# Graph attention with 8 heads, and the product that spreads a cycle's two maxima: from VectorE to GpSimd

## The chip, the core and the metric

The kernel runs on one core of a Trainium2 chip. The metric is the device time of one execution in microseconds (us). Before the change it is 3255.47 us, the median of three runs (3254.69 to 3258.14). Engines are named as the profile names them: PE is the matrix engine (TensorE; PEld are its weight loads), DVE is VectorE, ACT is ScalarE, POOL is GpSimd, and SP issues most of the DMAs. POOL issues DMAs too.

## The reference

Two layers of a graph network over 4096 nodes of 512 features, both with the same adjacency matrix.

```python
def _L0_gnn_ref(x1, x2, v, adj):          # 8 heads of 64 features
    scores = jnp.einsum('hnd,hmd->hnm', q, k)      # q scaled by 1/8
    scores = jnp.where(adj > 0, scores, NEG_FILL)
    attn = jax.nn.softmax(scores, axis=-1)
    out = jnp.einsum('hnm,hmd->hnd', attn, vv)
...
h = jnp.maximum(_layernorm(x), 0.0)
x = x + _L0_gnn_ref(h, L0_gnn_x2, L0_gnn_v, adj)
h = jnp.maximum(_layernorm(x), 0.0)
x = x + _L1_gnn_ref(h, adj, W_nb, b_nb, W_line, b_line, 64)
```

The second layer takes the mean of the first 64 neighbours of each node, and two linear maps with leaky ReLU. The change touches the first layer alone.

## The kernel before

The program runs in stages: `attention_inputs` (layer norm, transposed queries, the first masks), `attention` (the stage of the change), and `aggregate` (the second layer).

**The work of attention.** It goes head by head, and in a head in 16 steps of 256 query rows, 128 steps in all. A step has 8 tiles, of 32 query rows each: a tile lays these 32 rows out four times over the 128 partitions, once for each quarter of the 4096 keys, so that it is 128 partitions by 1024 columns. A cycle handles two tiles; a step has four cycles, and two steps (eight cycles, `CPP`) are a pair, the body of the loops. There are 512 cycles.

**A cycle, engine by engine.** PE makes the scores of both tiles (L371). DVE adds the mask to each tile and keeps each partition's largest value (`masked`, L671; the maxima are `cmax`, written by the accumulator read behind each). A query row lies on four partitions, so its true maximum is the largest of four partial ones. To bring them together, the two maxima of each partition are multiplied by a pattern `own` of 128 x 4 that is 1 in the column of the partition's own quarter and 0 elsewhere. This product, `own_max` (L494), has 8 columns. PE multiplies it by a 0/1 matrix (L450, "columns"), so that every partition sees the four partial maxima of its row; DVE reduces these to the negative maximum `nmax` (L505). ACT takes the exponential with that as the bias (L551) and sums. The rest of the cycle belongs to earlier cycles: DVE turns 32 x 32 blocks of the last cycle's exponentials (L502, twice), PE transposes a quarter of them (L396) and multiplies exponentials by values (L429). Once a step PE also makes the fold (L405) and the row sums (L440).

**What sets the order.** Each engine has its own program, written by hand, in which it goes through the cycles in order; `cycle_at` gives, for a lag, which older cycle an operation belongs to. Engines wait for each other by semaphores alone: `s_msk` counts masked tiles, `s_own_max` the products, `s_col` the columns products, `s_max` the reduced maxima. PE's program ends a cycle with the columns product, which waits for `s_own_max`, and the next cycle's scores stand behind it on the same queue. DVE's order in a cycle is masked, masked, product, transpose, reduce, transpose, and in the first head half a mask conversion (`masks.convert`, L148).

**POOL before.** In the first head it issues the loads of the adjacency rows (`adjacency`, `masks.load`, L139), four DMAs for each mask, into two buffers used in turn; each load waits until the mask two before it has been converted. Then it issues the loads of the next heads' keys and values (`load_head`, L652 and L654), which wait until the head two before is done. SP stores the converted masks, and loads the masks again in later heads.

Of the kernel before, what the change touches and what calls it, by code (L numbers as in the profile page):

```python
# [10 lines left out]
ALU = mybir.AluOpType  # L11
# [3 lines left out]
P = 128  # L15
N = 4096
D = 512
H = 8
DH = D // H
NB = N // P  # L20
RB = 2
ROWS = RB * P
RANGES = 4
# [7 lines left out]
SPH = STEPS // H  # L31
PAIRS = STEPS // 2
CPP = 2 * CYCLES
# [18 lines left out]
MPP = 2 * RB  # L52
PRE_MASKS = MPP - 1
# [4 lines left out]
def ge(eng, sem, value):  # L58

    if not isinstance(value, int) or value > 0:  # L60
        eng.wait_ge(sem, value)


def passed(eng, sem):


    eng.sem_inc(sem, 1)  # L67
# [54 lines left out]
def key_halves(x2t, rows):  # L122

    return x2t[rows, :].rearrange("d (a h c) -> h d a c", a=RANGES, h=2)
# [179 lines left out]
def attention(nc, ctx, c, adj, x2t, v, q_scr, mask_scr, att_scr, layer_1):  # L304
# [3 lines left out]
    def sb(name, shape, dt=F32):  # L308
        return ctx.enter_context(nc.sbuf_tensor(name, shape, dt))
# [4 lines left out]
    def sem(name):  # L314
        return ctx.enter_context(nc.semaphore(name))
# [9 lines left out]
    cmax = sb("cmax", [P, 2, 2])  # L325
    own = sb("own", [P, RANGES])
    own_max = sb("own_max", [P, 2, 2, RANGES])
# [8 lines left out]
    s_qk, s_msk, s_own_max, s_col, s_max, s_exp, s_xt, s_t, s_pt, s_pv, s_o, s_sum, s_fold, s_rden, s_att = (  # L336
        sem(f"s_{n}") for n in ("qk", "masked", "own_max", "columns", "max", "exp", "x_turned", "t", "pt", "pv",
                                "o", "sum", "fold", "rden", "att"))
    s_own = sem("s_own")
# [7 lines left out]
    s_pe_passed, s_dve_passed, s_sp_passed, s_pool_passed = (  # L347
        sem(f"s_{n}_passed") for n in ("pe", "dve", "sp", "pool"))
# [12 lines left out]
    with nc.Block() as block:  # L361
        @block.tensor
        def _(pe):
# [11 lines left out]
            def cycle(p, k, e, head=None):  # L375

                n, s, a, w, there = cycle_at(p, k, 0)
                if there:
                    if w == 0:
                        pe.wait_ge(s_q[a], 32 * p + 32)  # L380
                    if head is not None and k == 0:
                        pe.wait_ge(s_k[e], 32 * head)
                    scores(2 * n, s, a, 2 * w, 0, e)
                u, old, _, v, summed = cycle_at(p, k, SUM_LAG + 1)
                if summed and v == 0:
                    pe.wait_ge(s_rden, old + 1)
# [21 lines left out]
                for w in range(BURSTS):  # L408
# [12 lines left out]
                    for x in range(0, BK, 2):  # L421
                        for half in range(2):
# [3 lines left out]
                            else:  # L426
# [3 lines left out]
                                             moving, start=w == 0 and x == 0, stop=w == BURSTS - 1 and x == BK - 2)  # L430
                    last.then_inc(s_pv, 1)
                _, s, a, w, summing = cycle_at(p, k, SUM_LAG)
                if summing and w == 0:
                    pe.wait_ge(s_exp, TILES * s + TILES)
# [38 lines left out]
        @block.vector  # L473
        def _(dve):
            def cycle(p, k, converting=False):
                n, s, a, w, there = cycle_at(p, k, 0)
                if there:
                    b = w // 2
                    if w % 2 == 0 and converting:
                        dve.wait_ge(masks.s_conv, 2 * (MPP * p + RB * a + b) + 2)  # L480
                    if w % 2 == 0 and not converting:
                        dve.wait_ge(s_mld[RB * a + b], 16 * (p - MASK_PAIRS) + 16)
                    if w == 0:
                        ge(dve, s_pv, BURSTS * (s - 2) + BURSTS - 1)
                    for m in range(2):
                        j = 2 * w + m
                        dve.wait_ge(s_qk, 2 * n + m + 1)
                        passed(dve, s_dve_passed)
                        masked(dve, pr[a][:, j, :], ps[:, m, :, :].rearrange("p h c -> p (h c)"),
                               mask[RB * a + b][:, j % TPB * TW:(j % TPB + 1) * TW], cmax[:, k % 2, m:m + 1])\  # L490
                            .then_inc(s_msk, 1)

                    dve.wait_ge(s_msk, 2 * n + 2)
                    dve.tensor_tensor(own_max[:, k % 2, :, :], cmax[:, k % 2, :].unsqueeze(2).to_broadcast([P, 2, RANGES]),  # L494
                                      own[:, :].unsqueeze(1).to_broadcast([P, 2, RANGES]), ALU.mult)\
                        .then_inc(s_own_max, 1)
                u, _, older, v, before = cycle_at(p, k, 1)
                for m in range(2):
                    if before:
                        columns = pr[older][:, 2 * v + m, 0:XW]  # L500
                        dve.wait_ge(s_exp, 2 * u + m + 1)
                        dve.transpose(columns, columns).then_inc(s_xt, 1)  # L502
                    if there and m == 0:
                        dve.wait_ge(s_col, n + 1)
                        dve.tensor_reduce(nmax[:, k % 2, :],  # L505
                                          ps[:, 1, 0, 0:2 * RANGES].rearrange("p (m r) -> p m r", r=RANGES),
                                          AX.X, ALU.max, negate=True).then_inc(s_max, 1)
                    _, s, a, w, summed = cycle_at(p, k, SUM_LAG)
                    if m == 0 and summed and w == 0:
                        dve.wait_ge(s_sum, s + 1)  # L510
                        ge(dve, s_att, s - 1)
                        dve.reciprocal(rden[:, a, :], ps[:, 1, 0, 2 * RANGES:2 * RANGES + RB]).then_inc(s_rden, 1)  # L512
                t = PRE_MASKS + k // 2
                if converting and (not isinstance(p, int) or MPP * p + t < NB):
                    if not isinstance(p, int) or MPP * p + t >= MPP:
                        dve.wait_ge(s_msk, TPB * (MPP * (p - 1) + t + 1))
                    masks.convert(dve, p, t, k % 2)
            dve.memset(own[:, :], 0.0).then_inc(s_own, 1)
            dve.wait_ge(s_own, 1)
            for r in range(RANGES):  # L520
                dve.memset(own[QT * r:QT * r + QT, r:r + 1], 1.0).then_inc(s_own, 1)
            dve.wait_ge(s_own, 1 + RANGES)
            for p in range(2):
                for k in range(CPP):
                    cycle(p, k, converting=True)
            with dve.Fori(2, MASK_PAIRS - 1) as p:
                for k in range(CPP):
                    cycle(p, k, converting=True)
            for k in range(CPP):
                cycle(MASK_PAIRS - 1, k, converting=True)  # L530
            with dve.Fori(MASK_PAIRS, PAIRS) as p:
                for k in range(CPP):
                    cycle(p, k)
            for k in range(TAIL):
                cycle(PAIRS, k)
# [102 lines left out]
        @block.gpsimd  # L638
        def _(pool):
            def adjacency(t, k):  # L640

                pool.wait_ge(masks.s_conv, 2 * (t - 1))
                passed(pool, s_pool_passed)
                masks.load(pool, adj, t, k)

            def load_head(h, e):

                ge(pool, s_qk, TILES * SPH * (h - 1))
                ge(pool, s_pv, BURSTS * SPH * (h - 1))
                passed(pool, s_pool_passed)  # L650
                for half in range(2):
                    pool.dma_start(c.k_st[e][half * DH:(half + 1) * DH],  # L652
                                   key_halves(x2t, bass.ds(h * DH, DH))[half]).then_inc(s_k[e], 16)
                pool.dma_start(c.v_st[e][:, :, :], v[bass.ds(h, 1)].rearrange("o p t c -> (o p) t c"))\  # L654
                    .then_inc(s_v[e], 16)

            def first_head(j, count=MPP):

                for k in range(count):
                    adjacency(MPP * (j - 1) + PRE_MASKS + 2 + k, PRE_MASKS + k)  # L660

            with pool.Fori(1, SPH // 2 - 1) as j:
                first_head(j)
            first_head(SPH // 2 - 1, NB - MPP * (SPH // 2 - 2) - PRE_MASKS - 2)
            for h in range(1, H):
                load_head(h, h % 2)


def masked(dve, out, scores, mask, top):

    return dve.tensor_tensor_reduce(out=out, in0=scores, in1=mask, scale=1.0, scalar=LOWEST,  # L671
                                    op0=ALU.add, op1=ALU.max, accum_out=top)


def cycle_at(p, k, lag):

    q, w = divmod(k - lag, CYCLES)
    there = not isinstance(p, int) or 0 <= CPP * p + k - lag < CYCLES * STEPS
    return CPP * p + k - lag, 2 * p + q, q % 2, w, there
# [448 lines left out]
```

## Time and profile before

| what | us |
|---|---|
| median of three runs | 3255.47 |
| the profiled execution, its own time | 3258.85 |
| its span | 3257.2 |
| PE busy | 3086.1 (95%) |
| DVE busy | 2936.5 (90%) |
| ACT busy | 1925.1 (59%) |
| POOL busy | 157.2 (5%) |

The span runs from the first to the last instruction of the profiled execution. Attention takes the time from about 106 to 2480 us, its first head until about 400 us. Matmuls are pipelined and their ends are modelled, so two starts that follow each other say more about PE than a busy share. In a timeline row the bracket gives the time that the engine idled before it and who ended this, where the profile shows any.

### The profile page before, as it was taken

What the parts mean: (1) busy time and instruction counts of PE and PEld (TensorE: products, weight loads), DVE (VectorE), ACT (ScalarE), POOL (GpSimd) and SP (SyncE); (2) the same over time, 40 slices, a digit from 0 to 9 for tenths busy, and PEclk for the clock granted to TensorE, in tenths of its full rate; (3) what the DMA queues carried; (4) which work ended last, traced back from release to release, by engine and by line L of the source; (5) the groups of instructions that cost most, each with busy time, mean ns of one, the idle gap of its engine ahead of it and who ended that gap; (6) DMA issues with size and microseconds to landing.
All of it is one profiled execution on the core that took longest, in us unless ns stands there. A gap on an engine that the chain in (4) does not pass through costs nothing. (4 is left out here: it accounts for less than half of the span.)

```text
span 3257.2 us, 89816 instructions
## 1 busy us (share of the span) xinstructions
PE 3086.1 (95%) x33536; PEld 1754.8 (54%) x33536; DVE 2936.5 (90%) x5181; ACT 1925.1 (59%) x3380; POOL 157.2 (5%) x301
## 2 busy tenths in 40 slices
PE   2699999999999999999999999999997997799999
PEld 1344455555555555555555545555554443688887
DVE  3699999999999999999999989999996665999996
ACT  2566666666666666666666666666664222555554
POOL 1122100000000000000000000000000000111110
PEclk9899999999999999999999999999998999899999
DMA  8999953334334333433443343333332343788885
GB/s 219 232 219 222 243 184 128 129 128 155 128 129 154 129 128 129 140 128 129 136 145 126 126 140 130 127 126 127 128 127 68 101 116 83 158 182 179 184 179 124
DMA packets 312650, 477.72 MB, mean 147 GB/s; under 512 B 184384, under 2 KB 225344, under 8 KB 282688
## 3 DMA queue, kind: packets, MB, share of 16 engines
q1 hardware_dynamic: 280000, 389.61, 37.9%
q0 software_dynamic: 31696, 81.81, 13.0%
q8 instruction: 247, 4.05, 0.5%
q10 hardware_dynamic: 688, 2.10, 0.2%
q14 instruction: 19, 0.16, 0.0%
HBM read 406.32 MB, written 67.11 MB: 145 GB/s over the span
## 5 line engine op out<-in xcount | busy, mean ns | idle before, releaser
L551 ACT ACTIVATE pr<-pr,nmax 128x1024 f32<-128x1024 f32 x1024 | 1168.6, 1142 | 645.6 <-DVE nmax L505 642.4
L671 DVE CUSTOM_DVE_ANT_0 pr<-ps,mask 128x1024 f32<-128x1024 f32 x1024 | 1213.3, 1222 | 57.5 <-PE ps L371 43.9
L371 PE MATMUL ps<-k_st,q_st 64*32 64x512 f32 x16384 | 1008.2, 599 | 27.4 <-issue 16.2
L502 DVE STREAM_TRANSPOSE pr<-pr 128x768 f32<-128x768 f32 x1024 | 982.4, 966 | 0.6 <-ACT pr L551 0.6
L429 PE MATMUL po<-pr,v_st 128*64 128x256 f32 x6144 | 741.8, 383 | 0.3 <-DVE rden L512 0.3
L429 PEld LDWEIGHTS po<-pr,v_st 128*64 128x64 f32 x6144 | 407.8, 137 | 210.0 <-issue 43.1
L396 PEld LDWEIGHTS pt<-ident,pr 128*128 128x128 f32 x2048 | 215.6, 141 | 432.4 <-ACT pr L551 425.7
L371 PEld LDWEIGHTS ps<-k_st,q_st 64*32 64x32 f32 x16384 | 271.5, 105 | 311.6 <-issue 264.8
L1083 PE MATMUL p_o<-y_hi,keep_t 128*128 128x512 f32 x1024 | 399.6, 390 | 34.1 <-ACT keep_t L1041 34.1
L1083 PE MATMUL p_o<-y_lo,keep_t 128*128 128x512 f32 x1024 | 399.3, 390 | 0.0
L396 PE MATMUL pt<-ident,pr 128*128 128x128 f32 x2048 | 337.5, 288 | 0.9 <-ACT pt_sb L558 0.9
L996 DVE TENSOR_TENSOR_SCAN keep<-edge 128x4096 bf16<-128x4096 bf16 x32 | 278.1, 8692 | 34.9 <-DMA turned<-keep 15.3
L558 ACT ACTIVATE pt_sb<-pt 128x512 f32<-128x512 f32 x512 | 294.7, 576 | 21.6 <-PE pt L396 21.1
L1041 ACT ACTIVATE keep_t<-turned 128x1024 fp32r<-128x1024 bf16 x128 | 136.1, 1063 | 205.4 <-PE p_o L1083 192.9
L429 PE MATMUL po<-pt_sb,v_st 128*64 128x256 f32 x2048 | 249.8, 386 | 0.0
L1083 PEld LDWEIGHTS p_o<-y_hi,keep_t 128*128 128x128 f32 x1024 | 192.9, 188 | 75.5 <-ACT keep_t L1041 35.3
L894 PE MATMUL pl<-weights,ht 128*128 128x512 f32 x512 | 228.4, 599 | 0.0
L1083 PEld LDWEIGHTS p_o<-y_lo,keep_t 128*128 128x128 f32 x1024 | 192.7, 188 | 40.0
L551 ACT ACTIVATION_READ_ACCUMULATOR pr<-pr,nmax 128x1 f32 x1024 | 190.9, 186 | 0.0
L450 PEld LDWEIGHTS ps<-own_max,side 128*64 128x64 f32 x2048 | 139.9, 136 | 77.0 <-issue 33.1
L429 PEld LDWEIGHTS po<-pt_sb,v_st 128*64 128x64 f32 x2048 | 136.0, 137 | 77.7 <-issue 22.2
L894 PEld LDWEIGHTS pl<-weights,ht 128*128 128x128 f32 x512 | 95.3, 191 | 110.0 <-issue 108.4
(75 smaller groups left out, 1600.9 us busy)
## 6 DMA issues: line engine op xcount, KB each, us to landing
mask<-mask_scr SPq DMA_DIRECT2D x224, 1024.0 KB, 5.0
weights<-in_adj POOLq DMA_DIRECT2D x128, 256.0 KB, 7.8
mask_scr<-mask SPq DMA_DIRECT2D x64, 512.0 KB, 5.3
weights<-mask_scr POOLq DMA_DIRECT2D x128, 256.0 KB, 6.0
q_st<-q_scr SPq DMA_DIRECT2D x256, 64.0 KB, 4.4
xs<-in_x SPq DMA_DIRECT2D x4, 2048.0 KB, 29.3
q_scr<-qt SPq DMA_DIRECT2D x32, 256.0 KB, 7.8
att_scr<-att_sb SPq DMA_DIRECT2D x128, 64.0 KB, 4.6
```

The source lines that it names most:

```text
L371: last = pe.matmul(ps[QT * r:QT * r + QT, m, half, :], q_st[dims, a, QT * j:QT * j + QT], c.k_st[e][dims, r, :], start=True, stop=True)
L396: last = pe.matmul(pt[:, m, y, :], pr[a][:, 2 * w + m, XW + y * P:XW + (y + 1) * P], c.ident[:, :], is_transpose=True, start=True, stop=True)
L429: last = pe.matmul(po[half * DH:(half + 1) * DH, a, 0:ROWS], values[:, BK * w + x + half, :], moving, start=w == 0 and x == 0, stop=w == B ...
L450: last = pe.matmul(ps[half * DH:(half + 1) * DH, 1, 0, 0:2 * RANGES], c.side[:, DH:2 * DH], own_max[:, k % 2, :, :].rearrange("p m r -> p ...
L502: dve.transpose(columns, columns).then_inc(s_xt, 1)
L551: act.activation(pr[a][:, j, :], pr[a][:, j, :], ACT.Exp, bias=nmax[:, (k - 1) % 2, m:m + 1], accum_out=rsum[:, a, j:j + 1]).then_inc(s_ex ...
L558: act.activation(pt_sb[:, a, 2 * w:2 * w + 2, :, :], pt[:, :, :, :], ACT.Copy).then_inc(s_pt, 1)
L671: return dve.tensor_tensor_reduce(out=out, in0=scores, in1=mask, scale=1.0, scalar=LOWEST, op0=ALU.add, op1=ALU.max, accum_out=top)
L894: last = pe.matmul(dst[:, b, :], ht[:, b, k, :], weights[:, n, k, :], start=k == 0, stop=k == KB - 1)
L996: dve.tensor_tensor_scan(keep[:, b, :], edge[b][:, :], edge[b][:, :], -float(KEEP), ALU.add, ALU.min).then_inc(s_seen, 1)
L1041: act.activation(keep_t[:, g % 2], turned[:, g * G:(g + 1) * G, :], ACT.Copy).then_inc(s_kt, 1)
L1083: last = pe.matmul(p_o[:, i, :], keep_t[:, g % 2, m, :], y[:, G * g + m, :], start=(g == 0 and m == 0 and s == 0), stop=(g == NG - 1 and m ...
```

## The change

The product `own_max` is taken out of DVE's program and put into POOL's, with the same operands and the same semaphore signal behind it. POOL now goes through all 512 cycles, and in each waits for both masked tiles. Its DMA issues stand between these products: an adjacency load after the product of every second cycle of the first head, and the keys and values of the next head after the second pair of each head; those of head 1 come before the first cycle.

```diff
-                    dve.wait_ge(s_msk, 2 * n + 2)
-                    dve.tensor_tensor(own_max[:, k % 2, :, :], cmax[:, k % 2, :].unsqueeze(2).to_broadcast([P, 2, RANGES]),
-                                      own[:, :].unsqueeze(1).to_broadcast([P, 2, RANGES]), ALU.mult)\
-                        .then_inc(s_own_max, 1)
...
-            with pool.Fori(1, SPH // 2 - 1) as j:
-                first_head(j)
-            first_head(SPH // 2 - 1, NB - MPP * (SPH // 2 - 2) - PRE_MASKS - 2)
-            for h in range(1, H):
-                load_head(h, h % 2)
+            def cycle(p, k):
...
+                n = CPP * p + k
+                pool.wait_ge(s_msk, 2 * n + 2)
+                passed(pool, s_pool_passed)
+                pool.tensor_tensor(own_max[:, k % 2, :, :], cmax[:, k % 2, :].unsqueeze(2).to_broadcast([P, 2, RANGES]),
+                                   own[:, :].unsqueeze(1).to_broadcast([P, 2, RANGES]), ALU.mult)\
+                    .then_inc(s_own_max, 1)
...
+            def first_pair(p, count=MPP):
...
+                for k in range(CPP):
+                    cycle(p, k)
+                    if k % 2 == 0 and (not isinstance(p, int) or p > 0 or k > 0):
+                        m = (k - 2) // 2 % MPP
+                        q = p if k > 0 else p - 1
+                        t = MPP * q + PRE_MASKS + 2 + m
+                        if not isinstance(t, int) or t < NB:
+                            adjacency(t, PRE_MASKS + m)
...
+            pool.wait_ge(s_own, 1 + RANGES)
+            load_head(1, 1)
...
+            def head(h, loading, e):
+                with pool.Fori(0, 2) as j:
+                    pair(SPH // 2 * h + j)
+                if loading is not None:
+                    load_head(loading, e)
+                with pool.Fori(2, SPH // 2) as j:
+                    pair(SPH // 2 * h + j)
```

DVE's program in the loop over heads 1 to 7, one cycle. Before (L671 is `masked`, as two instructions; `s_masked` is the semaphore `s_msk` of the code, `s_columns` is `s_col`):

```order
L671 ISA pr,cmax<-ps,mask 128x1024 [waits s_qk]
L671 ISA cmax 128x1
L494 TENSOR_TENSOR own_max<-cmax,own 128x8 [waits s_masked]
L502 STREAM_TRANSPOSE pr<-pr 128x768 [waits s_exp]
L504 REGISTER_ALU
L505 TENSOR_REDUCE nmax<-ps 128x2 [waits s_columns]
```

After, where the same lines of code have the numbers 705, 497, 499 and 500:

```order
L705 ISA pr,cmax<-ps,mask 128x1024 [waits s_qk]
L705 ISA cmax 128x1
L497 STREAM_TRANSPOSE pr<-pr 128x768 [waits s_exp]
L499 REGISTER_ALU
L500 TENSOR_REDUCE nmax<-ps 128x2 [waits s_columns]
```

The product and its wait are gone, and the transpose follows the accumulator read; nothing else moved.

POOL's program in the loop of the first head, one adjacency load. Before (`s_conv` counts converted half masks):

```order
L662 ISA
L139 ISA [waits s_conv]
L139 DMA weights<-in_adj 32x4x1024
L139 ISA
L139 DMA weights<-in_adj 32x4x1024
L139 ISA
```

After:

```order
L663 TENSOR_TENSOR own_max<-cmax,own 128x8 [waits s_masked]
L637 ISA
L139 ISA [waits s_conv]
L139 DMA weights<-in_adj 32x4x1024
L139 ISA
L139 DMA weights<-in_adj 32x4x1024
L139 ISA
```

The load now stands behind a product, and so behind the masked tiles of its cycle.

## Rows read from the trace of the kernel before

**Rows 1.** Windows: stretch, its length, busy time by engine, PEclk, DMA share, GB/s.
```profile
110.00:390.00 280.00, 262.06 (x3263) 128.90 (x3253) 271.87 (x515) 167.71 (x311) 60.49 (x111) 0.97 0.99 221
390.00:2430.00 2040.00, 2024.84 (x26712) 1076.82 (x26704) 1973.12 (x3675) 1359.46 (x2560) 10.75 (x18) 1.00 0.40 136
```

**Rows 2.** Timeline, a plain cycle: start, length, engine, line, operation.
```profile
1506.32 1.95 PE L371 MATMUL ps<-k_st,q_st 64*32 64x512 f32 x32
...
1507.67 1.23 DVE L671 CUSTOM_DVE_ANT_0 pr<-ps,mask 128x1024 f32<-128x1024 f32 x1
...
1508.78 1.49 PEld L429 LDWEIGHTS po<-pt_sb,v_st 128*64 128x64 f32 x16 [0.17 <-issue]
...
1509.96 0.08 DVE L671 DVE_READ_ACCUMULATOR2_ANT cmax<- 128x1 f32 x1
1510.08 0.17 DVE L494 TENSOR_TENSOR own_max<-cmax,own 128x8 f32<-128x8 f32 x1
1510.16 0.97 DVE L502 STREAM_TRANSPOSE pr<-pr 128x768 f32<-128x768 f32 x1
1510.36 0.34 PEld L450 LDWEIGHTS ps<-own_max,side 128*64 128x64 f32 x4
...
1510.73 1.95 PE L371 MATMUL ps<-k_st,q_st 64*32 64x512 f32 x32
```

**Rows 3.** Timeline, the fold cycle that follows, and the next two scores.
```profile
1513.42 1.50 PEld L429 LDWEIGHTS po<-pr,v_st 128*64 128x64 f32 x16
...
1514.49 0.17 DVE L494 TENSOR_TENSOR own_max<-cmax,own 128x8 f32<-128x8 f32 x1
...
1514.99 0.36 PEld L450 LDWEIGHTS ps<-own_max,side 128*64 128x64 f32 x4
...
1515.37 1.95 PE L371 MATMUL ps<-k_st,q_st 64*32 64x512 f32 x32
...
1516.72 1.22 DVE L671 CUSTOM_DVE_ANT_0 pr<-ps,mask 128x1024 f32<-128x1024 f32 x1 [0.18 <-PE ps L371]
...
1520.01 1.95 PE L371 MATMUL ps<-k_st,q_st 64*32 64x512 f32 x32
```

**Rows 4.** Timeline, a cycle in the first head.
```profile
250.35 0.17 DVE L494 TENSOR_TENSOR own_max<-cmax,own 128x8 f32<-128x8 f32 x1
...
250.66 0.29 PE L450 MATMUL ps<-own_max,side 128*64 128x8 f32 x4 [0.22 <-DVE own_max L494]
250.90 1.95 PE L371 MATMUL ps<-k_st,q_st 64*32 64x512 f32 x32
...
252.26 0.65 DVE L148 TENSOR_SCALAR mask<-weights 128x2048 bf16<-128x2048 bf16 x1
...
252.83 1.21 DVE L671 CUSTOM_DVE_ANT_0 pr<-ps,mask 128x1024 f32<-128x1024 f32 x1
```

**Rows 5.** Timeline, POOL at the start of the program.
```profile
0.38 0.10 POOL L1118 MEMSET const-float32-0.0<- 128x1 f32 x1 [0.38 <-issue]
...
1.31 0.29 POOL L267 TENSOR_SCALAR_AFFINE_SELECT ident<-ident 128x128 f32<-128x128 f32 x1 [0.23 <-POOL ident L265]
...
7.56 4.14 POOL L279 TENSOR_SCALAR_AFFINE_SELECT side<-side 128x32 f32<-128x32 f32 x12
```

**Rows 6.** Timeline, conversions and adjacency loads.
```profile
62.41 0.69 DVE L148 TENSOR_SCALAR mask<-weights 128x2048 bf16<-128x2048 bf16 x1
63.39 1.62 POOL L139 DMA_DIRECT2D weights<-in_adj  x3 [51.69 <-DVE mask L148]
...
243.85 2.33 POOL L139 DMA_DIRECT2D weights<-in_adj  x4 [8.89 <-DVE mask L148]
...
257.14 0.65 DVE L148 TENSOR_SCALAR mask<-weights 128x2048 bf16<-128x2048 bf16 x1
```

**Rows 7.** DMA issues (last: us to landing), and waits in 110 to 390 us.
```profile
weights<-in_adj POOLq DMA_DIRECT2D x128, 256.0 KB, 7.8
...
DVE mask L148 <- DMA weights<-in_adj: 1.2, 1, 1.2
```

More of the change, by code:

```diff
@@ L660, in first_head, with pair @@
                     adjacency(MPP * (j - 1) + PRE_MASKS + 2 + k, PRE_MASKS + k)
-            with pool.Fori(1, SPH // 2 - 1) as j:
-                first_head(j)
-            first_head(SPH // 2 - 1, NB - MPP * (SPH // 2 - 2) - PRE_MASKS - 2)
-            for h in range(1, H):
-                load_head(h, h % 2)
+            def cycle(p, k):
[5 more added lines that the diff above has]
+                    .then_inc(s_own_max, 1)
+            def pair(p):
+                for k in range(CPP):
+                    cycle(p, k)
+            def first_pair(p, count=MPP):
+                for k in range(CPP):
+                    cycle(p, k)
+                    if k % 2 == 0 and (not isinstance(p, int) or p > 0 or k > 0):
[6 more added lines that the diff above has]
+            load_head(1, 1)
+            for p in range(2):
+                first_pair(p)
+            with pool.Fori(2, SPH // 2 - 1) as p:
+                first_pair(p)
+            first_pair(SPH // 2 - 1)
+            def head(h, loading, e):
[5 more added lines that the diff above has]
+                    pair(SPH // 2 * h + j)
+            with pool.Fori(1, H // 2) as g:
+                head(2 * g - 1, 2 * g, 0)
+                head(2 * g, 2 * g + 1, 1)
+            head(H - 1, None, None)
 def masked(dve, out, scores, mask, top):
```

## The prediction

> **What bounds the kernel now.** The windows come first. Between 390 and 2430 us, which is heads 1 to 7 of the attention, PE is busy 2024.84 of 2040 us and DVE 1973.12; in the first head (110 to 390) DVE is busy 271.87 of 280 and PE 262.06 [rows 1]. Two engines are almost full, and only the timeline tells which one waits for the other. A step of attention has four cycles of two tiles each: two plain ones, one with the fold product (L405) and one with the sum product (L440).
>
> A plain cycle in heads 1 to 7 [rows 2]. PE starts the scores at 1506.32. DVE's first masked operation starts at 1507.67 (1.35 later), and the second one's maximum is out at 1509.96 + 0.08 = 1510.04; call this moment e, 3.72 after the scores began. The own_max product runs on DVE from 1510.08 and is done at 1510.25 (e + 0.21). PE loads the weights of the columns product (L450) at 1510.36, and begins the next scores at 1510.73. The period is 4.41.
>
> Is PE waiting for the product at 1510.36? Its own weight loads before it end at 1508.78 + 1.49 = 1510.27, so 0.09 passes. In the fold cycle own_max is ready at 1514.49 + 0.17 = 1514.66, PE's own weight loads end at 1513.42 + 1.50 = 1514.92, and L450 starts at 1514.99: 0.07 with nothing left to wait for [rows 3]. So in a plain cycle PE is late by 0.02 at most: PE's own work sets the 4.41. In the first head, where PE does sit idle before L450 (0.22, ended by own_max), the product is done at 250.35 + 0.17 = 250.52 and the next scores start at 250.90, 0.38 later [rows 4]. With that, the loop that runs through the product takes 3.72 + 0.21 + 0.38 = 4.31: 0.10 shorter than PE's 4.41.
>
> And DVE? In the fold cycle it idles 0.18, ended by PE's scores, and starts at 1516.72, again 1.35 after the scores (1515.37) [rows 3]; in the plain cycle it starts after the same 1.35 [rows 2]. So it is PE that sets when DVE may begin, in both.
>
> **The change part by part.**
>
> DVE's product goes: one in each of 512 cycles. On DVE's own path it is the 0.20 between the start of the accumulator read (1509.96) and the transpose (1510.16), less the 0.08 that stands between product and transpose: 0.12 a cycle [rows 2]. In heads 1 to 7 it is worth nothing, because the next masked operation starts 1.35 after PE's scores and not when DVE is free; the 0.12 becomes idle time. In the first head DVE has half a mask conversion more in each cycle and starts the masked operation right behind it (252.83, with the scores at 250.90, 1.93 before) [rows 4]; there the 0.12 could count: 64 cycles less the first eight, 56 x 0.12 = 6 us.
>
> GpSimd's product comes in on the loop. Call D the time from e until own_max is there: 0.21 now. The loop becomes 3.72 + D + 0.38 = 4.10 + D, and PE waits as soon as this exceeds 4.41, so from D = 0.31 on. The fold and sum cycles last 4.64 (1510.73 to 1515.37 to 1520.01, [rows 2, 3]); they wait only from D = 0.54. No row shows this operation on GpSimd, so it is bounded. From below: PE's wake of 0.11 (1510.25 to 1510.36) [rows 2] and GpSimd's shortest row, a memset of one column, 0.10 [rows 5]: D = 0.21. From above: GpSimd's wake for a DMA that waits itself, 62.41 + 0.69 = 63.10 to 63.39, 0.29 [rows 6], and the longer of its selects, 0.29 [rows 5]: D = 0.58. The nearest row is the chain of 12 small selects in which each waits for the signal of the one before: 4.14 for twelve, 0.345 each, signal to signal [rows 5]. DVE reacts to its own signal in 0.04 (1510.04 to 1510.08) and PE to DVE's in 0.11 [rows 2], so I add 0.07 because here the signal comes from another engine, and 0.02 because there are two inputs and the end of a chain hides one reaction: D = 0.43. Then a plain cycle takes 4.53, 0.12 more. Heads 1 to 7 have 112 steps with two plain cycles each: 224 x 0.12 = 27 us. Fold and sum cycles: nothing.
>
> One rule gives another value. The Trainium skill, GPSIMD Engine Reference, section Performance versus the Vector engine, puts a two-input operation at about 2.6 clocks an element at 1.2 GHz and at 4497 ns for 2048 elements; that leaves 60 ns of fixed cost, and so, as an estimate from that page, some 80 ns for our 8 elements. No operation in this trace's rows that reads a tensor on GpSimd is that short. By the rule D would be about 0.2 and nothing would be lost in heads 1 to 7.
>
> The adjacency loads of the first head move. Before, GpSimd starts a mask's load as soon as the mask two before it is converted. Now the load stands behind the product of the cycle that follows. That cycle's masked work ends 2.37 after its start (1507.67 to 1510.04, [rows 2]), its start is 0.08 before the conversion's end (252.83 against 252.91, [rows 4]), and D follows, so the load starts 2.29 + 0.43 = 2.7 us later. What covers it: the four parts of the load at 243.85 take 2.33 to issue, the last begins near 245.6 [rows 6], and by the median of 7.8 [rows 7] it lands at 253.4; the conversion that uses it is at 257.14 [rows 6], 3.7 later. But one conversion waited for its load already (1.2 us, [rows 7]), so the cover is between 0 and 3.7, and the DMA engines are 0.99 busy in this stretch [rows 1]. There are two buffers, so a delay enters once per two masks, 14 times in the 28 masks from the fourth on. No cover: 14 x 2.7 = 38 us more. Full cover: the 6 us of DVE are gained. In the middle, with 1.85 of cover: 2.7 + 4 x 0.12 (the DVE time that is no longer there) - 1.85 = 1.3 of stall per two masks, less the 0.48 that DVE saves, 0.85 x 14 = 12 us. I take 12. GpSimd's 2.33 of issuing lies between two products that are about 4.9 apart, and delays none.
>
> The head loads: three issues of some 0.58 each (2.33 for four, [rows 6]), 1.7 us, now between two products 4.4 apart, so hidden unless the loop's own branch costs over 2 us. The first one moves from the end of the first head to its front, where it adds 2 MB to a stretch whose DMA engines are full. I cost both at 0, with -1 to +5 us for them together.
>
> Sum: 27 + 12 = 39 us on the profiled execution of 3258.85 us (its span is 3257.2, with 1.65 around it), which is 3.4 over the median of 3255.47; from the median, 3294 us.
>
> **The rivals.**
>
> A, GpSimd answers fast enough: D at or below 0.31. For it stands the memset row, against it the 0.345 of the selects [rows 5]. Then heads 1 to 7 don't change and the first head alone decides: -6 to +12 us, 3250 to 3267.
>
> B, DVE is the bound: for it, DVE's 97% [rows 1]; against it, the constant 1.35 after PE's scores. If DVE set every cycle, 512 x 0.12 = 61 us would go: 3194. It decides if the plain period falls below 4.41.
>
> C, GpSimd's read is held off by the DVE transpose, which now starts at e and lasts 0.97 [rows 2]: own_max would come at D = 0.97 + 0.21 = 1.18. Plain cycles take 5.28 (224 x 0.87 = 195), fold and sum cycles too (224 x 0.64 = 143), and the first head some 33 more: 371 us, 3626. In these rows no operation of GpSimd runs beside a transpose, so none excludes it. But the transpose takes 0.97 for 768 elements (1.26 ns each, [rows 2]), the conversion 0.65 for 2048 (0.32 ns each, [rows 4]): only the second runs at more than an element a clock. The Trainium skill, SBUF — State Buffer, section Who interferes with whom, has GpSimd locked out by a DVE instruction in a two-port mode, or with two SBUF inputs while GpSimd reads; by that rule the one-input transpose would not hold it off, and the conversion could.
>
> **How the numbers follow.** The forecast (D between 0.31 and 0.58) has 0.73, A 0.15, B 0.03, C and anything with D above 0.58 together 0.09. A measurement of this kernel tells 0.2%, 6.5 us, from no change. Faster: B and a quarter of A, 0.07. Same: the rest of A that stays under 6.5 us and the lowest edge of the forecast, 0.13. Slower: 0.80. The forecast's own range: D = 0.33 and a covered first head give some 1 us (224 x 0.02 = 4, less part of the 6); D = 0.58 gives 224 x 0.27 = 60 in the plain cycles, 224 x 0.04 = 9 in the fold and sum cycles, and 38 in the first head, 107 us. So 3256 to 3362; a little above for the edge of C: 3256 to 3370.
>
> **What would show it.** Right: the plain cycle at about 4.53 with PE idle before the columns product, ended by GpSimd's own_max; fold and sum cycles still at 4.64; from the accumulator read's end to own_max 0.43; conversions of the first head that wait for in_adj some 18 us in all where it was 1.2 (14 x 1.3). Wrong: the plain cycle at 4.41 (A) or less (B), or fold and sum cycles well over 4.64 (C). A loop branch that costs GpSimd more than the time between two products would show as one long wait of PE at every eighth cycle.

## The result, and the profile after

The kernel with the product on GpSimd takes 3297.84 us (median of four runs, 3295.58 to 3297.97) against 3256.8 us for the kernel before beside it (3254.69 to 3259.41). The ratio is 1.0121, with a 95% interval of 1.0106 to 1.0136: 41 us slower, where 39 had been forecast. The direction and the mechanism are those of the forecast; that the size fits so well is in part chance, as the terms below show.

The profiled execution took 3297.97 us, its span is 3296.3. Rows of its page: the busy times of the engines, and the two groups that the change touches (count, busy time and mean ns of one, idle time before them and what ended most of it):

```profile
PE 3105.5 (94%) x33536; PEld 1746.8 (53%) x33536; DVE 2888.9 (88%) x4669; ACT 1933.1 (59%) x3380; POOL 264.2 (8%) x813
...
L705 DVE CUSTOM_DVE_ANT_0 pr<-ps,mask 128x1024 f32<-128x1024 f32 x1024 | 1213.3, 1222 | 110.1 <-PE ps L371 101.2
L663 POOL TENSOR_TENSOR own_max<-cmax,own 128x8 f32<-128x8 f32 x512 | 102.2, 200 | 2201.9 <-DVE cmax L705 2201.9
```

DVE was relieved of 47.6 us of busy time (2936.5 before) and nothing of it became time saved: its masked operation now idles 110.1 us, 101.2 of them for PE's scores. GpSimd's product takes 200 ns.

The two windows that answer to [rows 1], the first head and heads 1 to 7:

```profile
110.00:390.00 280.00, 254.81 (x3170) 126.88 (x3156) 262.49 (x445) 165.67 (x305) 71.95 (x158) 0.97 0.99 223
390.00:2430.00 2040.00, 2015.41 (x26378) 1051.74 (x26382) 1905.97 (x3192) 1347.80 (x2524) 101.04 (x462) 1.00 0.39 134
```

PE is busy 9.4 us less of the same 2040, DVE 67 less: neither of the two full engines is what the cycle waits for now.

The timeline shows it. Four cycles, the last of a pair of steps and the first three of the next; the first row of each is PE's scores (L371):

```profile
1504.55 1.95 PE L371 MATMUL ps<-k_st,q_st 64*32 64x512 f32 x32
...
1508.20 0.08 DVE L705 DVE_READ_ACCUMULATOR2_ANT cmax<- 128x1 f32 x1
1508.20 0.97 DVE L497 STREAM_TRANSPOSE pr<-pr 128x768 f32<-128x768 f32 x1
1508.46 0.20 POOL L663 TENSOR_TENSOR own_max<-cmax,own 128x8 f32<-128x8 f32 x1 [4.45 <-DVE cmax L705]
...
1508.78 0.23 PEld L450 LDWEIGHTS ps<-own_max,side 128*64 128x64 f32 x4 [0.27 <-issue]
...
1509.18 1.95 PE L371 MATMUL ps<-k_st,q_st 64*32 64x512 f32 x32
...
1510.52 1.22 DVE L705 CUSTOM_DVE_ANT_0 pr<-ps,mask 128x1024 f32<-128x1024 f32 x1 [0.33 <-PE ps L371]
...
1512.81 0.08 DVE L705 DVE_READ_ACCUMULATOR2_ANT cmax<- 128x1 f32 x1
...
1513.08 0.20 POOL L663 TENSOR_TENSOR own_max<-cmax,own 128x8 f32<-128x8 f32 x1 [4.41 <-DVE cmax L705]
...
1513.39 0.23 PEld L450 LDWEIGHTS ps<-own_max,side 128*64 128x64 f32 x4 [0.25 <-issue]
...
1513.67 1.95 PE L371 MATMUL ps<-k_st,q_st 64*32 64x512 f32 x32
...
1518.32 1.95 PE L371 MATMUL ps<-k_st,q_st 64*32 64x512 f32 x32
...
1522.96 1.95 PE L371 MATMUL ps<-k_st,q_st 64*32 64x512 f32 x32
```

Take the second cycle, from 1509.18 to 1513.67. The second maximum is out at 1512.81 + 0.08 = 1512.89 (the prediction's e). GpSimd starts at 1513.08 and is done at 1513.28, so D is 0.39 in this cycle; over all 512 cycles the mean is 0.38 (0.18 until it starts, 0.20 for the operation). PE's weight load follows at 1513.39, and had idled 0.25 before it. The profile names nobody for this idle time ("issue"); that own_max ended it is read from the 0.11 between the two, as in [rows 2], and from experiment 3, where the profile names it. The next scores stand 0.39 behind own_max. The period is 4.49, where [rows 2] had 4.41. DVE's masked operation at 1510.52 idled 0.33 for the scores and starts 1.34 after them, as before. The fold and sum cycles still take 4.65 and 4.64 [rows 3]. The first cycle shown, which ends a pair, takes 4.63.

Where the 39.1 us between the two profiled executions lie, by the starts of PE's scores (differences of the rounded figures):

| stretch | before | after | more |
|---|---|---|---|
| before the first scores | 108.9 | 108.8 | -0.1 |
| first head (64 cycles) | 317.2 | 324.8 | 7.6 |
| heads 1 to 7 (447 periods) | 2048.5 | 2074.0 | 25.5 |
| from the last cycle's scores to the end | 782.7 | 788.7 | 6.0 |

Heads 1 to 7 by the place of the cycle in its pair (periods from scores to scores, summed):

| cycle | periods | before | after | more |
|---|---|---|---|---|
| plain, inside the pair (fourth and fifth) | 112 | 494.1 | 503.6 | 9.5 |
| plain, at its ends (first and eighth) | 111 | 514.3 | 526.8 | 12.5 |
| fold | 112 | 520.1 | 520.5 | 0.4 |
| sum | 112 | 520.0 | 523.1 | 3.1 |

Before, the two inner plain cycles have a median of 4.41; after, 4.50 and 4.49. Those at the ends of a pair were longer already. The last 6 us of the first table lie in stages that the change doesn't touch.

Of the 25.5 us, 3.8 lie in three single cycles that stand by the new place of the head loads: the cycle in which GpSimd now loads a later head's keys and values, or the second one behind it. With the load of head 3 the maxima are out at 803.28 and GpSimd issues until 804.14, so that PE gets own_max late (first three rows). Behind those of heads 4 and 6 PE stands idle among its matmuls, 1.38 (last row) and 0.83, for nothing that the profile shows; these two cycles are the 3.1 of the sum cycles.

```profile
803.56 0.58 POOL L649 DMA_DIRECT2D v_st<-in_v  x1
804.16 0.21 POOL L663 TENSOR_TENSOR own_max<-cmax,own 128x8 f32<-128x8 f32 x1
804.52 0.29 PE L450 MATMUL ps<-own_max,side 128*64 128x8 f32 x4 [0.54 <-POOL own_max L663]
...
1107.90 1.72 PE L429 MATMUL po<-pr,v_st 128*64 128x256 f32 x13 [1.38 <-issue]
```

All six kernels here that load heads at this point, behind a head's second pair, have such cycles: the six cycles from there on are above the median of their places by 1.1 to 7.8 us, summed over the heads. In the six others it is 0.1 at most. What holds PE is open.

### The profile page after: what moved, and what is told of

The parts are those of the page before. It is cut to its first block and busy times, and to the rows that moved or that the text cites. A ratio compares the mean times of both kernels' runs of the same rounds, so it can differ in the third digit from the quotient of the medians.

```text
span 3296.3 us, 90967 instructions
## 1 busy us (share of the span) xinstructions
PE 3105.5 (94%) x33536; PEld 1746.8 (53%) x33536; DVE 2888.9 (88%) x4669; ACT 1933.1 (59%) x3380; POOL 264.2 (8%) x813
## 5 line engine op out<-in xcount | busy, mean ns | idle before, releaser
L705 DVE CUSTOM_DVE_ANT_0 pr<-ps,mask 128x1024 f32<-128x1024 f32 x1024 | 1213.3, 1222 | 110.1 <-PE ps L371 101.2
L371 PE MATMUL ps<-k_st,q_st 64*32 64x512 f32 x16384 | 1009.7, 600 | 35.2 <-issue 20.4
L497 DVE STREAM_TRANSPOSE pr<-pr 128x768 f32<-128x768 f32 x1024 | 993.3, 970 | 0.6 <-ACT pr L546 0.6
L371 PEld LDWEIGHTS ps<-k_st,q_st 64*32 64x32 f32 x16384 | 279.5, 106 | 316.6 <-issue 292.3
L663 POOL TENSOR_TENSOR own_max<-cmax,own 128x8 f32<-128x8 f32 x512 | 102.2, 200 | 2201.9 <-DVE cmax L705 2201.9
L450 PEld LDWEIGHTS ps<-own_max,side 128*64 128x64 f32 x2048 | 120.9, 136 | 118.2 <-issue 101.3
```

The lines of the kernel that those rows point to most:

```text
L371: last = pe.matmul(ps[QT * r:QT * r + QT, m, half, :], q_st[dims, a, QT * j:QT * j + QT], c.k_st[e][dims, r, :], start=True, stop=True)
L450: last = pe.matmul(ps[half * DH:(half + 1) * DH, 1, 0, 0:2 * RANGES], c.side[:, DH:2 * DH], own_max[:, k % 2, :, :].rearrange("p m r -> p ...
```

## The experiments

"First head" and "heads 1 to 7" are the same two stretches of each kernel's profiled execution. Two kernels with the same first head, the one before and the first of experiment 4, differ there by 2.5 us (317.2 and 314.7), so a smaller difference in that stretch says nothing.

**1. What the product costs wherever it is made.** It is left out: own_max stays zero and the columns product waits for the masked tiles instead, so the row maxima are not found.

```
-                    pe.wait_ge(s_own_max, n + 1)
+                    pe.wait_ge(s_msk, 2 * n + 2)
...
-                    dve.tensor_tensor(own_max[:, k % 2, :, :], ...)
```

> The product is left out altogether on the kernel before: own_max is a constant zero and the columns product waits for the masked tiles themselves, so the row maxima are not found. This is the relief of DVE without any answer from GpSimd. By the theory that PE's own work sets the plain cycle, heads 1 to 7 keep 4.41 and 4.64 us a cycle and only the first head can gain, up to 6 us: 3250 to 3257 us against 3256.8. By the rival that DVE sets the cycle, 0.12 us in each of 512 cycles go: about 3196 us.

Measured: 3239.98 us, ratio 0.9954 (0.9939 to 0.9968); first head 308.1, heads 1 to 7 2036.6. The kernel before, run beside it, takes 3257.59; a gain of 18 us was not expected. In heads 1 to 7 it is no relief of DVE: the period of a plain cycle stays where PE's own work had it. Its scores, the next scores, and DVE's masked operation on these:

```profile
1504.85 1.95 PE L371 MATMUL ps<-k_st,q_st 64*32 64x512 f32 x32
...
1509.25 1.95 PE L371 MATMUL ps<-k_st,q_st 64*32 64x512 f32 x32
...
1510.60 1.22 DVE L670 CUSTOM_DVE_ANT_0 pr<-ps,mask 128x1024 f32<-128x1024 f32 x1 [0.18 <-PE ps L371]
```

4.40 for the plain cycle, and DVE's masked operation starts 1.35 after the scores, as before, having idled 0.18 for them. Had DVE been the bound (rival B), 61 us would have gone. The 12 us of heads 1 to 7 come from plain cycles that were longer than 4.41 before: with the product gone the four plain cycles of a pair all have a median of 4.409. So some cycles of the kernel before did wait for it; experiment 5 finds which. Another 9.1 us go in the first head. There PE waited for the product (15.1 us in 24 waits between 110 and 390, one of them in [rows 4]), but DVE is as full as before (271.63 of 280), so that its relief may be part of them too; this run can't tell the two apart.

**2. The relief of DVE.** The changed kernel, with DVE's old product made as well, into a tile that nobody reads.

```
+                    dve.wait_ge(s_msk, 2 * n + 2)
+                    dve.tensor_tensor(spare[:, k % 2, :, :], cmax..., own..., ALU.mult)
```

> The kernel after, with DVE's product made as well, into a spare tile that nobody reads: GpSimd's delay without the relief of DVE. By the theory the relief is worth nothing in heads 1 to 7 (DVE idles there waiting for PE's scores), so these keep 4.50 and 4.64, and the first head loses at most the 6 us that DVE's shorter cycle had gained: 3298 to 3304 us. By the rival that the relief had paid for a part of the delay, up to 0.12 us in each of 448 cycles come back: up to 3351 us.

Measured: 3295.13 us, ratio 1.0114 (1.0097 to 1.0131), beside 1.0121 (1.0106 to 1.0136) for the change itself; first head 322.1, heads 1 to 7 2075.3. Giving DVE its work back costs nothing: the time lies 3 us under the range. In the first head, where up to 6 us had been allowed for, 2.7 less are needed; but there DVE's waits for the adjacency loads also fell, from 7.6 to 0.7, so that only the net of the two is nothing.

**3. The answer's length.** GpSimd makes the product twice, the second behind the first one's signal.

```
+                pool.tensor_tensor(spare[:, k % 2, :, :], cmax..., own..., ALU.mult)\
+                    .then_inc(s_spare, 1)
+                pool.wait_ge(s_spare, n + 1)
```

> The kernel after, with GpSimd making the product twice, the second after the first's signal: the same engine and the same places, a longer answer. The answer becomes 0.38 + 0.36 = 0.74 us. By the theory every cycle of heads 1 to 7 then takes 3.72 + 0.74 + 0.39 = 4.85 us, the plain ones 0.35 more than after and the fold and sum cycles 0.21 more: 224 x 0.35 + 224 x 0.21 = 125 us, with some 10 in the first head: 3433 us. By the rival that the loss comes from the moved loads or the loop's branches and not from the answer's length: 3298 to 3310 us.

Measured: 3439.7 us, ratio 1.0563 (1.0546 to 1.0581); heads 1 to 7 2207.1. A plain cycle, from scores to scores:

```profile
1512.28 1.95 PE L373 MATMUL ps<-k_st,q_st 64*32 64x512 f32 x32
...
1515.91 0.08 DVE L712 DVE_READ_ACCUMULATOR2_ANT cmax<- 128x1 f32 x1
...
1516.18 0.20 POOL L665 TENSOR_TENSOR spare<-cmax,own 128x8 f32<-128x8 f32 x1 [4.41 <-DVE cmax L712]
...
1516.56 0.20 POOL L670 TENSOR_TENSOR own_max<-cmax,own 128x8 f32<-128x8 f32 x1 [0.18 <-POOL spare L665]
...
1516.90 0.29 PE L452 MATMUL ps<-own_max,side 128*64 128x8 f32 x4 [0.20 <-POOL own_max L670]
...
1517.15 1.95 PE L373 MATMUL ps<-k_st,q_st 64*32 64x512 f32 x32
```

The second product starts 0.38 behind the first: 0.20 of work and 0.18 to react, to GpSimd's own signal as to DVE's. The first three cycles of a step now have a median of 4.87. The first, a plain one, rises 0.38 over the change (4.488 to 4.870), all of the added answer; the fold cycle rises 0.22 (4.646 to 4.867), since it had 0.16 in hand. This ties the time to the loop through own_max. The first head takes 337.1, 12.3 more than with the change, though its conversions wait only 0.2 for their loads between 110 and 390: the answer's length counts there as well.

**4. The first head apart.** Three kernels: the change in heads 1 to 7 alone; the kernel before with adjacency loads that also wait for the masked tiles of the cycle that follows; and the kernel before with head 1's keys and values loaded at the front, as the change does.

```
+                    if converting:
...
+                        dve.tensor_tensor(own_max[:, k % 2, :, :], ...)
```

> GpSimd makes the product in heads 1 to 7 only; the first head is as before, with DVE's product and the adjacency loads at their old places. By the theory this keeps the loss of heads 1 to 7, 25 us by the profile, and drops that of the first head, 7 us: 3281 to 3289 us. By the rival that the moved loads of the first head are the cause: 3257 to 3265 us.

```
+                pool.wait_ge(s_msk, 4 * (t - PRE_MASKS) - 2)
                 masks.load(pool, adj, t, k)
```

> The kernel before, with one wait more: each adjacency load of the first head also waits until both masked tiles of the cycle behind the conversion are done, as it does in the kernel after. The product stays on DVE. If the later load is what the first head loses by, it grows by about as much as in the kernel after, 7 us or a little less, and heads 1 to 7 stay: 3261 to 3265 us against 3257. If the load has cover enough, or the loss comes from the first head load that moved to the front: 3256 to 3258 us.

```
+            load_head(1, 1)
             with pool.Fori(1, SPH // 2 - 1) as j:
...
-            for h in range(1, H):
+            for h in range(2, H):
```

> The kernel before, with the keys and values of head 1 loaded before the first cycle instead of at the end of the first head, as in the kernel after; nothing else moves. If the 2 MB in the busiest stretch of the DMA engines are what the first head loses by, about 7 us more: 3264 us. If not: 3256 to 3260 us.

| kernel | us | ratio (95%) | first head | heads 1 to 7 |
|---|---|---|---|---|
| change in heads 1 to 7 alone | 3284.47 | 1.0086 (1.0069 to 1.0103) | 314.7 | 2075.5 |
| late loads | 3265.93 | 1.0021 (1.0007 to 1.0036) | 324.2 | 2049.1 |
| head 1 loaded early | 3259.03 | 0.9993 (0.9983 to 1.0003) | 315.6 | 2046.7 |

Heads 1 to 7 cost 27 us by themselves, in the time (3284.47 against 3257.59) as in the stretch. The late loads alone add 7.0 us to the first head, about what the whole change adds there (7.6), and the early load of head 1 adds none. The loads of the other heads stay in their old places in these last two kernels. The waits of the conversions for their loads, in 110 to 390 us (total, times, longest), after and with late loads alone:

```profile
DVE mask L148 <- DMA weights<-in_adj: 7.6, 7, 1.8
```

```profile
DVE mask L148 <- DMA weights<-in_adj: 6.0, 5, 2.1
```

It was one wait of 1.2 [rows 7]. But experiment 2 keeps the late loads, has only 0.7 us of these waits and all of DVE's work, and its first head is still 4.9 longer than before. That, like the first head of experiment 3, points to a part of GpSimd's answer in the first head. How the 7.6 divide between it and the loads can't be told within the 2.5 of scatter.

**5. The ends of a pair.** In the kernel before, hardly any inner plain cycle is over 4.45 (3 of 112), but 44 of the 55 that end a pair are (their median is 4.53), and 28 of the 56 that begin one. The end of a pair, in its trace:

```profile
1111.38 1.95 PE L371 MATMUL ps<-k_st,q_st 64*32 64x512 f32 x32
...
1115.14 0.17 DVE L494 TENSOR_TENSOR own_max<-cmax,own 128x8 f32<-128x8 f32 x1
...
1115.42 0.34 PEld L450 LDWEIGHTS ps<-own_max,side 128*64 128x64 f32 x4
...
1115.62 0.24 PE L450 MATMUL ps<-own_max,side 128*64 128x8 f32 x4
1115.91 1.07 PE L371 MATMUL ps<-k_st,q_st 64*32 64x512 f32 x13
```

The scores start 0.29 behind the columns product here, and 0.17 behind it elsewhere. In PE's own queue the records between the two are a register operation of the loop (1115.585), the wait for the next step's queries (1115.695) and a semaphore event (1115.804), each 0.11 behind the other; in the cycle of [rows 2] there are only two such records, at 1510.437 and 1510.532, and both stand ahead of the columns product at 1510.56. So both kernels were run with these waits taken ahead of the wait for own_max, where they are met already.

```
+                    pe.wait_ge(s_msk, 2 * n + 1)
...
+                    if k % CYCLES == CYCLES - 1 and not (ends and k == CPP - 1):
+                        if k == CPP - 1:
+                            pe.wait_ge(s_q[0], 32 * p + 64)
+                        else:
+                            pe.wait_ge(s_q[1], 32 * p + 32)
...
                     pe.wait_ge(s_own_max, n + 1)
```

> The kernel before, with two of PE's waits for the next cycle's first scores (the masked tile that frees their PSUM bank, and the queries of a new step) taken ahead of the wait for own_max; both are satisfied by then, so what moves is PE's register and wait instructions, which in the cycles at the end of a pair stand exposed between the columns product and the next scores (0.29 us where it is 0.17 elsewhere). By the theory that the loop through the product already set these cycles in the kernel before, they fall from 4.53 to 4.41 us, 56 x 0.12 = 7 us, and heads 1 to 7 come near the 2036 us of the kernel without a product: 3244 to 3251 us. If these cycles are long for another reason: 3256 to 3260 us.

> The kernel after with the same two waits taken ahead. Between the columns product and the scores 0.25 us stand in its plain cycles, and 0.37 to 0.46 at the end of a pair; with 0.17 in both, the loop through GpSimd's product becomes 3.72 + 0.38 + 0.11 + 0.03 + 0.17 = 4.41, about PE's own. By the theory most of the loss in heads 1 to 7 goes: 224 x 0.08 + 56 x 0.12 = 25 us, 3270 to 3282 us. If what stands there is the start of the matmuls and not PE's instructions: 3290 to 3298 us.

With the product on DVE: 3249.88 us, ratio 0.9975 (0.9966 to 0.9984), as expected, and the fastest kernel here that does the whole computation. The cycle that ends a pair, from its scores to the next:

```profile
1106.73 1.95 PE L372 MATMUL ps<-k_st,q_st 64*32 64x512 f32 x32
...
1110.49 0.17 DVE L506 TENSOR_TENSOR own_max<-cmax,own 128x8 f32<-128x8 f32 x1
...
1110.97 0.24 PE L461 MATMUL ps<-own_max,side 128*64 128x8 f32 x4
1111.14 1.95 PE L372 MATMUL ps<-k_st,q_st 64*32 64x512 f32 x32
```

4.41, with the scores 0.17 behind the columns product. Heads 1 to 7 fall by 8.3, of which the cycle that ends a pair gives 6.2 (260.4 to 254.2) and the one that begins it 3.0.

With the product on GpSimd: 3286.1 us, ratio 1.0088 (1.0073 to 1.0103), 12 us off the change, where 16 to 28 had been expected by the theory and 8 at most otherwise. One cycle:

```profile
1121.07 1.95 PE L372 MATMUL ps<-k_st,q_st 64*32 64x512 f32 x32
...
1124.98 0.20 POOL L675 TENSOR_TENSOR own_max<-cmax,own 128x8 f32<-128x8 f32 x1 [4.45 <-DVE cmax L717]
1125.29 0.23 PEld L461 LDWEIGHTS ps<-own_max,side 128*64 128x64 f32 x4 [0.27 <-issue]
1125.32 0.29 PE L461 MATMUL ps<-own_max,side 128*64 128x8 f32 x4
1125.54 1.04 PE L372 MATMUL ps<-k_st,q_st 64*32 64x512 f32 x9
```

The period is 4.47 (1121.07 to 1125.54) and the scores come 0.22 behind the columns product, not 0.17: where PE stood idle before them, those four matmuls take 0.29 and not 0.24. With it the loop is 3.72 + 0.38 + 0.11 + 0.03 + 0.22 = 4.46, and so 0.05 over PE's own 4.41. Another 2.4 us of the shortfall are head loads: 6.2 us lie in the cycles behind them here, and 3.8 with the change.

**6. A wait that is hidden.** A PSUM bank of its own for the columns product, which PE then makes between the two scores of the next cycle; DVE's reduce goes behind both transposes. Once with the product on GpSimd, once on DVE.

```
+    cl = psum("cl", [P, 2, KW // 2])
...
+                    pe.wait_ge(s_own_max, u + 1)
...
+                        last = pe.matmul(cl[half * DH:(half + 1) * DH, (k - 1) % 2, 0:2 * RANGES], ...)
                     scores(2 * n + 1, s, a, 2 * w + 1, 1, e)
```

> The kernel after with its wait hidden: the columns product gets a PSUM bank of its own and is made in the next cycle, between the scores of the two tiles, and DVE reduces it behind both transposes. GpSimd's answer then has about a microsecond more. By the theory that the answer's length on PE's queue is the whole loss of heads 1 to 7, their plain cycles return to PE's 4.41: the loss of 25 us goes, as in the kernel without a product (2036 us for these heads), and only the first head's remains: 3245 to 3265 us. By the rival that GpSimd's work itself holds up DVE (a shared port) or its loops are late: about 3298 us still.

> The kernel before with the same rearrangement: own PSUM bank, columns product between the two scores, reduction behind both transposes, and the product on DVE. It is the partner of the kernel with GpSimd's product in that place. By the theory both have the same heads 1 to 7, with plain cycles at 4.41, and this one keeps the first head of before: 3240 to 3257 us. If with the wait hidden DVE's own 0.12 us a cycle decides, this one is up to 50 us slower than its partner.

Measured: 3394.44 us on GpSimd, ratio 1.0406 (1.0379 to 1.0433), and 3380.32 us on DVE, 1.0362 (1.0336 to 1.0389). A plain cycle's product on GpSimd, and its use in the fold cycle that follows:

```profile
1505.62 0.20 POOL L666 TENSOR_TENSOR own_max<-cmax,own 128x8 f32<-128x8 f32 x1 [4.64 <-DVE cmax L708]
...
1505.92 1.09 PE L372 MATMUL ps<-k_st,q_st 64*32 64x512 f32 x16
...
1506.94 0.20 PEld L395 LDWEIGHTS cl<-own_max,side 128*64 128x64 f32 x4 [0.84 <-issue]
```

The wait is hidden as meant: own_max is there at 1505.82, 1.12 before PE uses it, and the plain cycle has a median of 4.72 in both kernels, so that it doesn't matter there who makes the product. (The 14 us between the two kernels are mostly head loads, 7.8 us in the cycles behind them, and the first head, 4.2.) But 4.72 is 0.31 over the 4.41 of before. In the plain cycles of both kernels the stretch from the scores to PE's transposes, in which the scores are now parted (x16 where x32 stood), has a median of 2.26 where it was 1.88, and the rest of the cycle 2.46 where it was 2.53. So the gain expected of it failed on a price that had not been counted, and it is paid where the scores are parted; why PE needs 0.38 more there was not taken apart.

## Why the prediction was right or wrong

**What bounds the kernel: right inside a pair, wrong at its ends.** PE's work sets the inner plain cycle of before and DVE only follows it: with the product gone that cycle stays at 4.41, and in heads 1 to 7 DVE's relief is worth nothing (experiments 1 and 2). The step that missed is that "in a plain cycle PE is late by 0.02 at most". It was read from one plain cycle and laid on all 224. Of the 111 at the ends of a pair 72 were over 4.45, and where the pair ends the loop through own_max set them, as PE's own instructions stood behind the wait. There was no 0.10 to spare in these, and after the change the last cycle of a pair takes 4.63.

**The answer of GpSimd: right mechanism, D too large.** The term "D = 0.43" measures 0.38. The 0.345 per select of [rows 5] was the right row to stand near; the 0.07 for a signal from another engine was not needed, since GpSimd reacts in 0.18 to either. By the prediction's own loop, 4.10 + 0.38 = 4.48, and the inner plain cycles have medians of 4.49 and 4.50: the formula held. So the 27 us of heads 1 to 7 were 25.5 by misses that cancel: 9.5 instead of 13.4 (112 x 0.12) in the inner plain cycles, 12.5 at the ends of a pair, where the spare was wrong as well as D, and 3.1 in two sum cycles behind head loads, for which nothing had been counted.

The Trainium skill's rule for two inputs (GPSIMD Engine Reference, Performance versus the Vector engine) gave 80 ns as an estimate, and would have made D about 0.2; it is not borne out at this size: the row has 200 ns.

**The first head: right in direction, 12 forecast and 7.6 found.** The adjacency load starts later behind the conversion that frees its buffer, as these rows of after show:

```profile
245.11 0.65 DVE L148 TENSOR_SCALAR mask<-weights 128x2048 bf16<-128x2048 bf16 x1
...
248.23 0.20 POOL L663 TENSOR_TENSOR own_max<-cmax,own 128x8 f32<-128x8 f32 x1 [4.57 <-DVE cmax L705]
...
249.01 2.33 POOL L139 DMA_DIRECT2D weights<-in_adj  x4 [0.58 <-issue]
```

The conversion ends at 245.76 and the load starts 3.25 later. It was 0.78 before (from 243.07, where the conversion before [rows 6]'s load ended), so it is 2.5 later, where 2.7 had been worked out. The term that was mis-sized is the stall: "18 us in all" measures 7.6, in 7 waits and not 14. There was more cover than the 1.85 us taken, the middle of their bounds. The 6 us that DVE's relief could have given back don't show in the net (experiment 2), and a part of GpSimd's answer in the first head, to which experiments 2 and 3 point, was not counted.

**The head loads: nothing forecast (-1 to +5) and 3.8 found.** The early load of head 1 costs nothing that shows (experiment 4). The others were to be hidden between two products 4.4 apart; one of the six held the next product up, and behind two more PE stood idle. The 3.8 are part of the 25.5.

**The sum.** 27 + 12 = 39 stands against 25.5 + 7.6 = 33 where the change acts. That the span grew by 39.1 is in part chance: 6.0 us lie behind attention. In the chain that ended last 4.7 of them stand in two places of the second layer, a load of `weights` from `mask_scr` and the matmuls behind it. Before:

```profile
2779.32 8.97 DMA weights<-mask_scr
...
2791.32 460.92 PE p_o L1083 x2032
```

After:

```profile
2813.37 11.11 DMA weights<-mask_scr
...
2827.51 463.46 PE p_o L1117 x2032
```

Of the other kernels that load late from GpSimd's loop in the first head three have this load at 10.8 to 11.6, but the one with two products has 8.6, and all others have 8.5 to 9.8. What makes it is open.

**The rivals.** A, D at or below 0.31, fell by the measured 0.38. B, DVE as the bound, fell by experiments 1 and 2. C, a product held off by the transpose, fell in the first rows of the timeline: the transpose runs from 1508.20 to 1509.17 and the product from 1508.46 to 1508.66, inside it, in 0.20. That agrees with the Trainium skill, SBUF — State Buffer, Who interferes with whom, by which a one-input instruction outside the two-port modes doesn't lock GpSimd out.

## What to carry to other kernels

An operation on the loop between two engines is priced from the signal before it to the signal behind it, not by the busy time it frees elsewhere: here 0.38 against 0.21, on an engine that was 92% idle, outweighed 48 us of relief on one that had to wait anyway. The slack of such a loop is read from every kind of cycle, the first and the last of a loop body too, before it is multiplied by their number. And what can be asked before a late signal (waits that are long met, the registers they need) belongs ahead of it on the waiting engine: that alone gained 0.25% (0.16 to 0.34).

## What the hardware showed that was not expected

- GpSimd reacts in 0.18 us to DVE's signal as to its own and makes the product of 128 x 8 in 0.20, 0.38 from signal to signal, while DVE's transpose runs beside it. PE reacts to GpSimd's signal in 0.11, as it did to DVE's.
- Wait and register instructions of PE that stand behind a late wait show: the scores of a new pair came 0.12 us later behind the columns product than others (0.29 against 0.17).
- Parting the 32 score matmuls with the four of the columns product between them goes with 2.26 us in place of 1.88 until PE's transposes, and with a plain cycle of 4.72 in place of 4.41, though the matmuls are the same in number.
- Loads of a head's keys and values, issued between two of GpSimd's products, go with single cycles that are up to 3.1 us longer (1.8 with the change, where PE idles 1.38 among its matmuls); by their old place none is seen.
